# Moving GpSimd's power and row normalisation of the last sequences, and VectorE's splits by one step

### What is the reference?

```python
x = x + retention(layernorm(x), Wq, Wk, Wv, theta)              # scores * 0.96875**(i-j), causal
x = x + cross_attention(layernorm(x), ctx, 16 heads of 16, causal, softmax(scores / 16))
h = layernorm(x)                                                # (2048, 256), 8 sequences of 256
probs = softmax(h @ gate_w.T); e = argmax(probs)                # 16 experts
place = cumsum(one_hot(e)) - 1; keep = place < 160              # 160 slots an expert
x = x + keep * probs[e] * (relu(h @ w1[e]) @ w2[e])             # w1 256x1024, w2 1024x256
```

### Which lines change?

`norm3` of the seventh sequence (b = 6 = LATE) moves on GpSimd from step 108 to 111, behind the last select of sequence 8, which stands on step 110; that of the eighth moves from 120 to 123. For b = 6 its two row operations leave GpSimd and are done by VectorE in visit 4, behind the wait for `rstd3`. Those of b = 7 stay on GpSimd. VectorE's `split` stands one step later than GpSimd's `rest`, which stays.

```diff
@@ norm3(b), GpSimd
-                if b >= LATE:
+                if b == B - 1:
                     pool.wait_ge(rstd3, b + 1)
                     pool.wait_ge(pj_pe, 10 * (PAIRS - 2 + b % 2) + 2)
                     for q in range(2):
@@ visit(b, 4), VectorE
                     dve.tensor_copy(rec[:, r, :, D + 3:REC].bitcast(U32),
                                     cst[:, C_TOK + 2 * b:C_TOK + 2 * b + 2].rearrange("p (q a) -> p q a", a=1))
+                    if b == LATE:
+                        dve.wait_ge(pj_pe, 10 * (PAIRS - 2 + b % 2) + 2)
+                        for q in range(2):
+                            dve.tensor_scalar(late_rows(b)[:, q, :], rec[:, r, q, 0:D], rec[:, r, q, D:D + 1],
+                                              rec[:, r, q, D + 1:D + 2], ALU.subtract, ALU.mult).then_inc(late_ok, 1)
@@ the steps, VectorE
-                if split_at(T):
-                    split(*split_at(T))
+                if split_at(T - 1):
+                    split(*split_at(T - 1))
@@ tables
-POOL_LAST = {NORM: 9, 5: 15}
+POOL_LAST = {NORM: 12, 5: 15}
```

### What does the profiler show before the change?

How to read it: one execution, slowest core, us unless ns; L and a number is a source line. 1 busy time by engine, 2 the same in 40 slices (tenths; PEclk the granted TensorE clock), 3 DMA queues, 4 the chain that set the end, 5 groups by cost and what they waited for, 6 DMA issues and landing times.

```text
span 435.2 us, 8373 instructions
## 1 busy us (share of the span) xinstructions
PE 396.5 (91%) x3246; PEld 334.7 (77%) x3246; DVE 227.7 (52%) x624; ACT 153.1 (35%) x315; POOL 167.0 (38%) x250
## 2 busy tenths in 40 slices
PE   8899989887999899979898769999999999999990
PEld 8798658545766677657666548999999999999990
DVE  4689665888568877697786346121322222223110
ACT  3222431344657367636565632212121122122110
POOL 4547561154328556554544645111112211111221
PEclk9999999999999999999999989999999999999996
DMA  7950173737114700281001026699987877881000
GB/s 240 339 143 0 61 193 86 243 84 194 23 44 138 204 28 25 80 230 59 27 26 40 34 56 225 185 383 380 325 275 247 277 236 235 268 266 34 11 20 8
DMA packets 53303, 64.97 MB, mean 149 GB/s; under 512 B 5244, under 2 KB 48173, under 8 KB 53264
## 3 DMA queue, kind: packets, MB, share of 16 engines
q1 hardware_dynamic: 50096, 60.09, 43.7%
q0 software_dynamic: 2304, 3.85, 2.8%
q10 hardware_dynamic: 864, 0.50, 0.4%
HBM read 43.04 MB, written 9.51 MB: 121 GB/s over the span
## 4 chain that ended last, share of the span: by engine, by line
PE 75%; DVE 11%; issue 3%; POOL 3%; SPq 3%; ACT 3%; DMA 1%; DVEq 0%; POOLq 0%; ACTq 0%
PE bank L1410 16%; PE bank L1386 16%; PE bank L1121 5%; PE bank L1207 4%; PE bank L1260 3%; PE bank L1041 2%; PE bank L1051 2%; PE bank L1152 2%; PE bank L1000 2%; PE bank L1398 2%; PE bank L1140 2%; PE bank L1186 2%; PE bank L1117 2%; DVE mx L817 2%; SPq L332 1%
## 5 line engine op out<-in xcount | busy, mean ns | idle before, releaser
L527 POOL DMA_INDIRECT out_dram<-region_q x32 | 29.2, 914 | 125.7 <-DVE region_q L976 120.9
L469 POOL TENSOR_SCALAR_AFFINE_SELECT pT<-pT 128x256 f32<-128x256 f32 (+1 forms) x96 | 47.6, 506 | 47.4 <-ACT pT L605 46.2
L605 ACT ACTIVATE pT<-bank 128x512 f32<-128x512 f32 x96 | 55.9, 595 | 22.6 <-PE bank L1186 11.9
L985 DVE TENSOR_SCALAR region_q<-bank 128x480 f32<-128x480 f32 x16 | 10.5, 657 | 81.9 <-PE bank L1386 81.9
L546 ACT ACTIVATE region_q<-bank 128x320 f32<-128x320 f32 (+1 forms) x40 | 18.7, 470 | 93.8 <-PE bank L1410 59.7
L817 DVE TENSOR_REDUCE mx<-bank 128x2 f32<-128x512 f32 x64 | 42.3, 682 | 2.9 <-PE bank L1152 2.7
L1410 PE MATMUL bank<-region_q,region_k 128*128 128x160 f32 x256 | 36.4, 300 | 0.0
L1386 PE MATMUL bank<-region_q,region_k 128*128 128x160 f32 x256 | 36.1, 299 | 0.0
L668 ACT ACTIVATE region_q<-bank 128x480 f32<-128x480 f32 (+1 forms) x32 | 16.1, 504 | 54.7 <-PE bank L1386 54.7
L1386 PEld LDWEIGHTS bank<-region_q,region_k 128*128 128x128 f32 x256 | 35.2, 190 | 0.0
L1410 PEld LDWEIGHTS bank<-region_q,region_k 128*128 128x128 f32 x256 | 35.0, 190 | 0.0
(11 more groups left out here) (189 smaller groups left out, 853.5 us busy)
## 6 DMA issues: line engine op xcount, KB each, us to landing
region_k<-in_L_ffn_w_dram SPq DMA_DIRECT2D x16, 1024.0 KB, 6.2
region_w<-in_L_ffn_w_dram SPq DMA_DIRECT2D x8, 1024.0 KB, 5.9
region_v<-in_L_ffn_w_dram SPq DMA_DIRECT2D x8, 1024.0 KB, 5.7
region_q<-parts SPq DMA_DIRECT2D x48, 128.0 KB, 2.4
region_k<-parts SPq DMA_DIRECT2D x48, 128.0 KB, 2.4
slots<-blank SPq DMA_DIRECT2D x1, 2600.0 KB, 14.5
region_q<-slots SPq DMA_DIRECT2D x16, 162.5 KB, 5.1
cx<-in_ctx_dram SPq DMA_DIRECT2D x4, 512.0 KB, 4.6
```

Of the source, the lines that this page charges most:

```text
L469: pool.affine_select(out=view, in_=view, compare_op=ALU.is_ge, fill=0.0, base=0, pattern=[[0, heads], [1, P]], channel_multiplier=-1).then ...
L527: pool.indirect_dma_start(out=out_rows, out_offset=bass.IndirectOffsetOnAxis(ap=xd[:, e % XR, j, D + 3:REC].bitcast(U32), axis=0), in_=yo[ ...
L605: act.activation(pT[:, n % 6, :], bank[2 + n % 2], ACT.Exp, scale=1.0 / D ** 0.5).then_inc(exp_ok, 1)
```

### What were the times without the change?

| what | before |
|---|---|
| median of three runs | 442.98 us |
| the profiled execution's own time | 437.14 us |
| its span | 435.2 us |
| PE busy | 396.5 us (91%) |
| DVE, ACT, POOL busy | 227.7, 153.1, 167.0 us |
| granted clock, mean | 0.989 |
| DVE 128x256 subtract and multiply (L719, same shape), median | 0.428 us |
| PE weight load L1140 waited for DVE maxima, 100 to 260 us | 1.2 us |
| slot rows for the experts, SyncE's 16 loads, median to landing | 5.1 us |

### What did the forecast say?

In the closing stretch TensorE was taken to follow a chain through other engines, not its own load. Terms: 2.1 - 0.2 + 0.3 = 2.2 us off 442.98, so 440.8 us; range 438.2 to 443.0.

### What happened to the run time?

The edit saved 0.79% of the run time.

The changed kernel took 437.66 us (median of 14 runs, 435.21 to 440.56), the kernel before 440.55 us beside it (14 runs, 437.96 to 443.83). The ratio is 0.9921, 95% interval 0.9895 to 0.9947, so 2.3 to 4.6 us less, 3.5 us at the middle (the two medians lie 2.9 us apart). The three runs that stand ahead of the prediction are among the 14 of before: their median, 442.98 us, lay 2.4 us above that of all of them.

What follows compares the result with a forecast made beforehand.

Steps and rivals of the forecast that it cites:

- the closing stretch: From the last value products to the first expert: products 3.4 us earlier, transposes 2.1 us, before 0.2 us is lost.
- The collision: Before the first expert: its slot rows land behind the second expert's weights, so VectorE's normalising ends 0.2 us late.
- The splits: VectorE's splits one step later: up to 5.0 us of VectorE's idle time freed, counted as 0.3 us off the time.
- the stacking transfers: Transfers of stacked parts after the splits: held by SyncE's own issue, so they hardly move; no separate size given.
- The level: Starting time of the whole kernel before the change, from which the forecast gain was taken: 442.98 us.

### Why was the prediction right in the closing stretch and wrong in the time?

The main cause of the measured outcome is two gains in two places: a shorter chain in the closing stretch, where TensorE had waited 3.40 us for GpSimd's select, and value additions on VectorE that no longer stand behind a split. With GpSimd's power behind the selects and VectorE's normalising alone the kernel took 438.4 us, ratio 0.9937 (0.9904 to 0.9971); with the splits a step later alone 438.87 us, ratio 0.9963 (0.9935 to 0.9991). Their product, 0.990, agrees with the 0.9921 (0.9895 to 0.9947) of both. Each alone is clear of no change, but each interval is wide, and how the 3.5 us are shared is known only roughly.

**The closing stretch was forecast at 1.9 us and gave 1.8.** The forecast was that the last value products would start near 254.3 us once GpSimd's 2.45 us of row work stood behind the last select; they started at 254.38. It was that the transposes behind them would gain only 2.1 us, since ScalarE's gate exponentials, bound to VectorE's argmax, stand ahead of the copy that the transposes need; they gained 2.31. The first expert's products started at 271.07 us instead of 272.85, 1.8 us earlier. The changed kernel had come into this stretch 0.16 us late (ScalarE's last exponentials at 252.97 against 252.81), so the stretch itself gave 1.9 us, 0.4 of it because the kernel before ran it partly at half clock.

**The collision was foreseen and taken too small.** The forecast gave 0.2 us for it. The slot rows of the first expert are asked for at 255.99 us, and the second expert's weights, which wait for the last value products, now go out at 255.29 instead of 258.99. The rows landed in 5.7 us instead of 2.4, VectorE idled 2.04 us, and the lead over the kernel before fell from 2.61 us at the last output projection (260.14 against 262.75) to 1.8 at the first expert. The step that was mis-sized is who waits for the slot rows. The forecast had VectorE's normalising of them end near 262.1 us, 0.2 late; it ended at 262.42. But VectorE's residual addition of the last rows stood behind it and started 2.20 us after the projection's first product instead of 1.22, which alone took 1.0 us of the lead; 0.15 of it came back by the first expert. With the weights held until the rows had landed, they took 2.2 us and the closing was 0.90 us shorter in the profile; the timed runs could not resolve that. So the term is 0.8 to 0.9 us in the profiles. That the sum of this stretch came out all the same is partly luck: the stretch ahead of it had gained 2.6 us at the output projection where 2.1 was forecast, 0.4 of it from half clock that the forecast did not count.

The Trainium skill, page "DMA: Bandwidth & Descriptors", section "Queues, rings and completion order", says that each DMA engine takes turns between the queues that have work for it, a packet at a time. These traces agree in kind: 162.5 KB behind 2 MB of another queue took 5.7 and 7.2 us, more than 2.4 and less than the 7.3 and 8.9 us of the weight transfers.

**The splits were forecast at 0.3 us, and this term failed.** The kernel with them alone was 1.6 us faster (0.4 to 2.9). In the four profiles whose middle had no half clock it took 145.31 us before and 143.72 to 144.22 with the splits a step later, 1.1 to 1.6 us less. The forecast looked at VectorE's waits for GpSimd (5.0 us) and then asked of TensorE only whether it waited for the maxima (1.2 us). The row to look for was TensorE's wait for whatever VectorE does behind a split, and it stood in the same list: 5.0 us in three waits for the value additions, which free the bank of the projection's last piece. The fourth split stood in front of them. With the splits moved the wait is 1.1 us.

The 4 us do not all arrive. In the three profiles with all four moved and no half clock in the middle nearly all of the gain stands in the last pair: from the turning of the fifth sequence's maxima to that of the sixth it took 23.9 us instead of 25.2, while from the first to the fifth it took 84.3 to 84.8 us instead of 84.7. At the second pair the stacked parts took it back. With only the fourth split moved TensorE was 2 us earlier there and then waited 2.6 us for them instead of 0.7. At the third pair another wait grew, that for the one-hot rows of VectorE's gate, from 0.65 to 1.19 us.

With only the fourth split moved the waits for the value additions fell as far, and the time was 0.9993 (0.9965 to 1.0021); the last pair took 24.5 us. So part of the gain seems to need the other three, but the intervals of the two runs overlap, and how it is shared is left open. The forecast also had the stacking transfers held by SyncE's own issue and hardly moving. For the second pair that was right: with the fourth split alone their last three began at 106.29 us against 106.41, and with all four moved at 106.97 to 107.77 against 106.41 to 107.23 in the four profiles with the splits where they were.

**The level was wrong.** The forecast took its gain off 442.98 us, a median of three runs. Fourteen runs of the same kernel have 440.55, from 437.96 to 443.83. Of the 3.1 us between the forecast 440.8 and the measured 437.66, 2.4 are this, and the other 0.7 is how much more than 2.2 us the two medians lie apart (2.9). The ratio puts the gain at 3.5 us (2.3 to 4.6), which is more than the 2.2 forecast. The profiled execution of before, at 437.14 us, lay 5.8 us below the median beside it, and that was a sign that three runs did not fix the level.

**The clock is an open rival for part of the gain.** In all three profiles in which TensorE idles 3.4 us waiting for the last select it is at 1.2 GHz, half of full, around or just behind that wait, and in the profiles without the wait it is not. The runs say the same on average: mean granted clock 0.981 before, 0.985 with the whole change, 0.987 with the power and rows alone, 0.981 with the splits alone. Within one kernel the slower runs are those of lower clock. In the 54 runs of the kernel before that stand beside the other kernels, 0.010 less clock went with 3.1 us more (correlation -0.87). If that held between kernels too, the clock would account for about 1.2 of the 3.5 us, and for 1.7 of the 2.8 that the power and rows alone gave; for the splits alone it would account for nothing. This is an estimate from the times and clocks of those runs, and one test speaks against it. With 50 products put into the wait of the kernel before the clock stayed at its full level there, the mean rose to 0.985, and the kernel took 441.4 us, ratio 1.0031: no gain. In its profile half clock behind the wait was worth 0.4 us, because the stretch there waits for VectorE and ScalarE more than for TensorE. But those runs were longer than the kernel before for a reason that was not found, so the test does not settle it. The profiles give the power and rows 1.8 us in the closing (35.98 against 37.79), 0.4 of it from the half clock of the kernel before, and the interval of the timed 2.8 (1.3 to 4.2) holds that.

### What carries over to other kernels?

When an instruction moves on an in-order engine, look for everyone who waits for what stands behind it, by the waited-for tile, not only for the one consumer that comes to mind. When a chain is shortened, list the transfers that its milestones set off: here 2 MB of weights overtook the 162.5 KB that the chain needs next, and gave back 0.8 to 0.9 us. And take the level from as many runs as the spread wants; with single runs 6 us apart, three are not enough for a range of 5 us. When a wait is removed, ask too what the engine would have waited for next: here the stacked parts took back what the value additions had freed.

### What did the hardware show that was not expected?

Two 128x256 subtract-and-multiply operations took 2.45 us on GpSimd in the kernel before and 0.73 us together on VectorE in the changed one (1.22 against 0.41 us each). The Trainium skill, page "Trainium Architecture — The Big Picture", section "The five engines, in one table", calls GpSimd 2 times slower than VectorE in streaming elementwise work; this trace has 3 times, and goes before it.

The clock fell to 1.2 GHz for 3.4 us, or 6.8, at places that changed from profile to profile: three of eight kernels had 6.8 us or more of it in the middle and one had 3.4, for 147 to 151 us instead of 144 to 145. The stretch at 243 us stood in the three profiles with all four splits moved and in none of the others. Why it lies there is open. Single profiles of these kernels are therefore compared stretch by stretch, those with the same half clock against each other.
